# Two-layer feature-interaction kernel: a reordered prologue, and h spread by sixteen SBUF-to-SBUF copies instead of through DRAM

## The chip, the cores and the metric

The kernel runs on one core of a Trainium2 chip. The metric is the device time of one execution in microseconds. Before the change it is 1387.57 us, the median of 3 runs (1387.03 to 1389.08).

## What is computed

There are 512 samples of 64 features with 64 embedding entries each, all in float32. Two layers follow each other. Each multiplies every feature of the input x with every feature of the running h, entry by entry, and mixes the 4096 products with a weight matrix:

```python
x0 = x[:, :, None, :]
h = x
xs = []
for W, b in ((W1, b1), (W2, b2)):
    z = (x0 * h[:, None, :, :]).reshape(b_, f0 * f0, d)
    h = jax.nn.relu(jnp.einsum('oc,bcd->bod', W, z) + b[None, :, None])
    xs.append(h)
pooled = jnp.sum(jnp.concatenate(xs, axis=1), axis=2)
return pooled @ Wfc.T + bfc
```

## The kernel before

The batch is cut into 32 pairs. A pair is two halves of 8 samples, so one row of a pair has W = 1024 columns (512 a half). VectorE (DVE) and GpSimd (POOL) make the products z, TensorE (PE) multiplies them with the weights and sums them in PSUM: layer 1 in acc1, layer 2 in acc2.

The work of a pair is in units. In layer 1 the product of x with itself is symmetric, so it takes 4 units and one "diagonal" piece (zd, from diag0 and diag1); layer 2 takes 8 units. A unit is four chunks, and a chunk is one 128 x 1024 tile of products. For a chunk PE runs two matmuls (one a half), which stand in the trace as four records. A pair is then 12 x 4 + 1 = 49 chunks.

For each unit ScalarE (ACT) copies one row slot of x into a PSUM buffer, operand (line 288). DVE multiplies three of the four chunks (two in every fourth unit) by it (line 384), and POOL the others, from SBUF (line 428). z is a ring of four units: the maker of unit n waits until PE has used unit n - 4.

The loop runs in steps. Step s holds layer 1 of pair s + 1 (units 0 to 3), its diagonal, and layer 2 of pair s (units 4 to 11). Layer 2 needs h of the pair: after the diagonal ACT makes h1, 64 features of each half on 64 partitions, from acc1 (line 304). The products of layer 2 want h in another place: hrep has on each of the 128 partitions the four features that this partition is multiplied with, for both halves, 16 KB a partition and 2.1 MB in all. hrep has two buffers, one per parity of the pair.

Before the change h goes there through DRAM. ACT's queue stores h1 with four DMAs into a scratch tensor h_scratch (lines 312 and 314). SP's queue then loads hrep from it with three DMAs, to partitions 0 to 104, 105 to 119 and 120 to 127 (line 224).

SP's queue is written out by hand and waits in order. In step s it loads the diagonal's operands of pair s + 2, then the eight x slots of pair s + 2. Each slot waits until DVE and POOL have made one of the units 4 to 11 of step s. The load of hrep for pair s + 1 comes behind the eighth slot, so behind the making of unit 11. DVE and POOL wait for it before unit 4 of step s + 1, with the four layer-1 units of step s + 1 in between.

Weights of layer 1 come as two arrays w1 and w1t that DVE adds in place. In the prologue they come in two parts (columns 0 to 3, line 390, and the rest, line 399), and w1t lies for that time in the last buffer of z. PE starts layer 1 of pair 0 with unit 0, chunk by chunk, and starts unit 1 when the second sum is done.

Of the kernel before, what the change touches and what calls it, by code (L numbers as in the profile page):

```python
# [33 lines left out]
P = 128  # L34
FEAT = 64
# [10 lines left out]
MAIN = MATCH * (NBLK // 2 - 1)  # L46
SPARE = MATCH * (NBLK // 2)
NSPARE = P - SPARE
# [5 lines left out]
KS = NBLK // 2 - 1  # L54

ORDER = [MATCH] + 2 * list(range(MATCH))
HROWS = (1 + MATCH + KS) * BLK

# [6 lines left out]
V_CHUNKS = (3, 2, 3, 3)  # L67
DMA = 16


def partition_features():

    feats = np.zeros((P, SLOTS), np.int64)
    hblk = np.zeros(P, np.int64)
    four = np.arange(BLK)
    for n in range(MATCH):
        for k in range(1, KS + 1):
            p = n * KS + k - 1
            feats[p] = np.concatenate([(n + 2 * k) % MATCH * BLK + four, n * BLK + four])
            hblk[p] = (n + k) % MATCH  # L80
        feats[MAIN + n] = np.concatenate([MATCH * BLK + four, n * BLK + four])
        hblk[MAIN + n] = n
    for s in range(NSPARE):
        one, two = ORDER[s] * BLK, ORDER[s + NSPARE] * BLK
        feats[SPARE + s] = [one, one + 1, two, two + 1, one + 2, one + 3, two + 2, two + 3]
        hblk[SPARE + s] = MATCH
    return feats, hblk


def feature_order():  # L90

    return np.array([ORDER[r // BLK] * BLK + r % BLK for r in range(FEAT)])


def build(nc, x, xp, w1, w1t, w2, bias, wfc, bfc, out):
    with ExitStack() as ctx:
# [23 lines left out]
        w1t_s = z[:, RING - 1].rearrange("p c t -> p (c t)")[:, 0:(C1 + 1) * FEAT].rearrange(  # L120
# [7 lines left out]
        h_dram = nc.dram_tensor("h_scratch", [2, HROWS, W], F32, kind="Internal").ap()  # L128

        weights_loaded = sem("weights_loaded")  # L130
        w1_loaded = sem("w1_loaded")
        w1_summed = sem("w1_summed")
        w2_loaded = sem("w2_loaded")
        w1_rest_loaded = sem("w1_rest_loaded")
# [14 lines left out]
        h1_stored = sem("h1_stored")  # L149
# [8 lines left out]
        SLOT_DMAS, DIAG_DMAS, STORE_DMAS, H_DMAS, W_DMAS = 1, 4, 4, 3, 3  # L158
# [37 lines left out]
        def rows(tensor, index, row, dims, run_rows=1):  # L196
            whole = tensor[index]
            return bass.AP(tensor=whole.tensor, offset=whole.offset + row * W,
                           ap=[[step * W, n] for step, n in dims] + [[1, run_rows * W]])

        @block.sync
        def _(sp):
# [30 lines left out]


            load_slot(0, 0, BLK)
            load_slot(0, 0, 0)
            sp.dma_start(w1s[:, 0:BLK, :], w1[:, 0:BLK, :]).then_inc(w1_loaded, DMA)
            sp.dma_start(w1t_s[:, 0:BLK, :], w1t[:, 0:BLK, :]).then_inc(w1_loaded, DMA)
            for slot in range(1, BLK):
                load_slot(0, 0, slot)  # L240
            load_slot(0, 0, BLK + 1)
            sp.dma_start(w1s[:, BLK:, :], w1[:, BLK:, :]).then_inc(w1_rest_loaded, DMA)
            sp.dma_start(w1t_s[:, BLK:, :], w1t[:, BLK:, :]).then_inc(w1_rest_loaded, DMA)
            for slot in range(BLK + 2, SLOTS):
                load_slot(0, 0, slot)
            load_diag(0)
            sp.dma_start(bias_s[:, :], bias).then_inc(weights_loaded, DMA)
            sp.dma_start(wfc_s[:, :, :], wfc).then_inc(weights_loaded, DMA)
            sp.dma_start(bfc_s[:, :], bfc).then_inc(weights_loaded, DMA)
            for slot in range(SLOTS):  # L250
                load_slot(1, 1, slot)
            sp.dma_start(w2s[:, :, :], w2).then_inc(w2_loaded, DMA)
            sp.wait_ge(zd_ready, 1)
            load_diag(1)
            load_h(0, 0, STORE_DMAS * DMA, None)
            def step(s, parity, half):
                if is_last(s):
                    return
                stored, before = value((s + 2) * (STORE_DMAS * DMA)), value(number(s, 0))
                if fixed(s) and s + 2 >= PAIRS:  # L260
                    load_h(s + 1, 1 - parity, stored, before)
                    return
# [10 lines left out]
                load_h(s + 1, 1 - parity, stored, before)  # L273
# [8 lines left out]
        def _(act):  # L282
# [8 lines left out]
            def pool_rows(layer, g, h, done):  # L291
                for b in range(TILE_B):
# [5 lines left out]
            def layer1_end(g, parity, half):  # L298

                act.wait_ge(zd_used, g + 1)  # L300
                if not (fixed(g) and g == 0):
                    act.wait_ge(h1_stored, g * (STORE_DMAS * DMA))
                    act.wait_ge(h1_pooled, g)
                act.activation(h1[:, :], acc1[:, :], ACT.Relu, bias=bias_s[:, 0:1]  # L304
                               ).then_inc(h1_ready, 1)
                act.wait_ge(h1_ready, g + 1)

                if not (fixed(g) and g < 2):
                    act.wait_ge(h_loaded[parity], half * (H_DMAS * DMA))
# [7 lines left out]
                pool_rows(0, g, h1, h1_pooled)  # L317
# [10 lines left out]

            for b in range(BLK):
                act.wait_ge(xb_loaded[0][b], SLOT_DMAS * DMA)  # L330
                fill(-1, b, BLK + b, 0)
            act.wait_ge(weights_loaded, W_DMAS * DMA)

            def step(s, parity, half):
                last = is_last(s)
                for i in range(first_unit(s), UNITS):
                    if i < ONE:
# [3 lines left out]
                        if fixed(s) and s == 0 and i == BLK - 2:  # L341
                            layer1_end(0, 0, 0)
# [10 lines left out]
                    if i == ONE + BLK and not last:  # L353
                        layer1_end(s + 1, 1 - parity, half + (1 if parity else 0))
# [11 lines left out]
        def chunks(i):  # L366

            return V_CHUNKS[i % BLK]

# [7 lines left out]
        def _(dve):  # L377
            def make(s, i, parity):
                n, (place, buffer) = number(s, i), at(s, i)
                if not (fixed(n) and n < RING):  # L380
# [6 lines left out]


            dve.wait_ge(w1_loaded, 2 * DMA)
            dve.tensor_tensor(w1s[:, 0:BLK, :], w1s[:, 0:BLK, :], w1t_s[:, 0:BLK, :], ALU.add  # L390
                              ).then_inc(w1_summed, 1)
            dve.wait_ge(operand_ready, 1)
            many = chunks(0)
            for a in range(many):
                dve.wait_ge(x_first[a], SLOT_DMAS * DMA)
                dve.tensor_tensor(z[:, 0, a, :], xs[:, 0, a, :], operand[0][:, :], ALU.mult  # L396
                                  ).then_inc(zv_ready if a == many - 1 else zv_first, 1)
            dve.wait_ge(w1_rest_loaded, 2 * DMA)
# [186 lines left out]
```

## Time and profile before

| | us |
|---|---|
| median of 3 runs | 1387.57 |
| the profiled execution, its own time | 1388.64 |
| its span, first to last instruction | 1386.8 |
| PE busy in it | 1356.8 |
| DVE, POOL, ACT busy | 1180.0, 1189.4, 546.8 |

The profiled execution has 1.8 us outside its span and is 1.1 us above the median. PE's mean granted clock was 0.993 of full speed. PE's busy time counts a matmul from its start to its modelled end.

### The profile page before, as it was taken

To read this page: it belongs to the slowest core of one execution; us is meant where nothing else is said; L and a number is where in the kernel's file an instruction comes from. 1 tells how busy PE (TensorE), PEld (TensorE's weight loads), DVE (VectorE), ACT (ScalarE), POOL (GpSimd) and SP (SyncE) were. 2 spreads that over 40 slices of the span, in tenths; PEclk is the share of its full clock that TensorE was granted. 3 is DMA by queue.
4 is the path that set the end of the run, shared out by engine and by line. 5 is a ranking of instruction groups with operands and counts; after the bars stand their busy time and mean duration, and the time that the engine had idled before them with its cause. 6 is when DMAs were issued, how large, how long until landed. Compare 5 with 4: busy or idle time off the path is not lost.

```text
span 1386.8 us, 18961 instructions
## 1 busy us (share of the span) xinstructions
PE 1356.8 (98%) x6276; PEld 484.4 (35%) x6276; DVE 1180.0 (85%) x389; ACT 546.8 (39%) x1427; POOL 1189.4 (86%) x420
## 2 busy tenths in 40 slices
PE   5799999999999999999999999999999999999998
PEld 1233333333333333333333333333333333333332
DVE  7588988888988889888889888888888888888875
ACT  2334344434344344344344444343443443443432
POOL 6588989888888889898889898988888888888983
PEclk9899999999999999999999999999999999999999
DMA  9656655655656666566566556566566555565520
GB/s 349 166 165 188 195 168 171 181 168 177 200 158 181 173 171 192 182 172 181 155 191 191 172 171 185 160 178 200 165 173 180 179 177 186 169 185 161 162 72 1
DMA packets 59269, 240.95 MB, mean 174 GB/s; under 512 B 9718, under 2 KB 9974, under 8 KB 55030
## 3 DMA queue, kind: packets, MB, share of 16 engines
q1 hardware_dynamic: 51446, 228.69, 55.8%
q10 hardware_dynamic: 7808, 12.07, 3.0%
q8 instruction: 9, 0.15, 0.0%
q14 instruction: 6, 0.05, 0.0%
HBM read 228.66 MB, written 12.06 MB: 174 GB/s over the span
## 4 chain that ended last, share of the span: by engine, by line
PE 96%; DMA 2%; DVE 1%; SPq 0%; ACT 0%; ACTq 0%; issue 0%
PE acc L477 96%; DMA hrep<-h_scratch 1%; DMA z<-w1t 1%; DVE z L384 0%; DVE w1s L399 0%; SPq L213 0%; ACT h L324 0%; DMA h_scratch<-h 0%; ACTq L312 0%; SPq L224 0%; PE acc L530 0%; ACTq L314 0%; DVE pooled L417 0%; ACT h L304 0%; ACT h L359 0%
## 5 line engine op out<-in xcount | busy, mean ns | idle before, releaser
L477 PE MATMUL acc<-z,w2s 128*64 128x512 f32 x4096 | 889.1, 594 | 10.4 <-DVE z L384 7.8
L384 DVE TENSOR_TENSOR z<-hrep,operand 128x3072 f32<-128x3072 f32 (+1 forms) x256 | 779.7, 3085 | 135.8 <-DMA hrep<-h_scratch 77.2
L428 POOL TENSOR_TENSOR z<-hrep,xs 128x1024 f32<-128x1024 f32 (+1 forms) x256 | 742.1, 2927 | 107.0 <-PE acc L477 61.8
L288 ACT COPY operand<-xs 128x1024 f32<-128x1024 f32 x384 | 386.2, 1014 | 656.7 <-DVE z L384 375.9
L477 PEld LDWEIGHTS acc<-z,w2s 128*64 128x64 f32 x4096 | 315.9, 137 | 578.2 <-issue 565.4
L477 PE MATMUL acc<-z,w1s 128*64 128x512 f32 x2048 | 450.0, 597 | 15.6 <-DVE z L396 8.0
L428 POOL TENSOR_TENSOR z<-xs 128x1024 f32<-128x1024 f32 (+1 forms) x128 | 372.7, 2933 | 73.9 <-PE acc L477 62.6
L384 DVE TENSOR_TENSOR z<-xs,operand 128x2048 f32<-128x2048 f32 (+1 forms) x127 | 391.4, 3085 | 47.0 <-ACT operand L288 36.9
L477 PEld LDWEIGHTS acc<-z,w1s 128*64 128x64 f32 x2048 | 158.4, 138 | 300.9 <-issue 291.8
L294 ACT ACTIVATE h<-h 128x64 f32<-128x64 f32 x256 | 61.7, 243 | 77.6 <-issue 77.6
L324 ACT ACTIVATE h<-acc,bias_s 128x64 f32<-128x64 f32 x248 | 73.9, 322 | 12.8 <-PE acc L477 12.8
L436 POOL TENSOR_TENSOR zd<-diag 96x1024 f32<-96x1024 f32 x32 | 76.0, 2375 | 0.0
L324 ACT ACTIVATION_READ_ACCUMULATOR h<-acc,bias_s (+1 forms) x248 | 53.2, 215 | 0.0
L304 ACT ACTIVATE h<-acc,bias_s 128x512 f32<-128x512 f32 x32 | 22.0, 688 | 70.8 <-PE acc L477 70.8
L294 ACT ACTIVATION_READ_ACCUMULATOR h<-h (+1 forms) x256 | 47.9, 187 | 0.0
L477 PE MATMUL acc<-zd,w1s 96*64 96x512 f32 x128 | 33.3, 592 | 0.0
L477 PEld LDWEIGHTS acc<-zd,w1s 96*64 96x64 f32 x128 | 9.9, 138 | 17.6 <-issue 17.6
L417 DVE TENSOR_REDUCE pooled<-h 128x8 f32<-128x512 f32 x1 | 0.7, 686 | 10.6 <-ACT h L359 10.6
L359 ACT ACTIVATE h<-acc,bias_s 128x512 f32<-128x512 f32 x1 | 0.7, 687 | 17.5 <-PE acc L477 17.5
L399 DVE TENSOR_TENSOR w1s<-w1s,z 128x832 f32<-128x832 f32 x1 | 4.4, 4354 | 3.4 <-DMA z<-w1t 3.4
L390 DVE TENSOR_TENSOR w1s<-w1s,z 128x256 f32<-128x256 f32 x1 | 0.4, 426 | 6.3 <-DMA z<-w1t 6.3
L396 DVE TENSOR_TENSOR z<-xs,operand 128x1024 f32<-128x1024 f32 x3 | 3.6, 1219 | 0.1
(8 smaller groups left out, 3.5 us busy)
## 6 DMA issues: line engine op xcount, KB each, us to landing
xs<-xp SPq DMA_DIRECT2D x256, 512.0 KB, 3.3
hrep<-h_scratch SPq DMA_DIRECT2D x32, 1680.0 KB
diag<-x SPq DMA_DIRECT2D x64, 256.0 KB, 3.8
diag<-x SPq DMA_DIRECT2D x64, 128.0 KB, 3.6
h_scratch<-h ACTq DMA_DIRECT2D x64, 128.0 KB
hrep<-h_scratch SPq DMA_DIRECT2D x32, 240.0 KB
hrep<-h_scratch SPq DMA_DIRECT2D x32, 128.0 KB
h_scratch<-h ACTq DMA_DIRECT2D x64, 56.0 KB
```

The source lines that it names most:

```text
L288: act.copy(operand[at(s, i)[1]][:, :], xs[:, x_parity, slot, :]).then_inc(operand_ready, 1)
L294: last = act.activation(h2[:, cols], h[:, cols], ACT.Copy, accum_out=pooled[:, layer, g, b:b + 1])
L304: act.activation(h1[:, :], acc1[:, :], ACT.Relu, bias=bias_s[:, 0:1]).then_inc(h1_ready, 1)
L324: last = act.activation(h2[:, cols], acc2[:, cols], ACT.Relu, bias=bias_s[:, 1:2], accum_out=pooled[:, 1, g, b:b + 1])
L359: act.activation(h2[:, :], acc2[:, :], ACT.Relu, bias=bias_s[:, 1:2]).then_inc(h2_last, 1)
L384: dve.tensor_tensor(z[:, place, 0:many, :], vectors(s, i, parity, 0, many), operand[buffer][:, :].unsqueeze(1).broadcast_to((P, many, W)), ...
L396: dve.tensor_tensor(z[:, 0, a, :], xs[:, 0, a, :], operand[0][:, :], ALU.mult).then_inc(zv_ready if a == many - 1 else zv_first, 1)
L399: dve.tensor_tensor(w1s[:, BLK:, :], w1s[:, BLK:, :], w1t_s[:, BLK:, :], ALU.add).then_inc(w1_summed, 1)
L417: dve.tensor_reduce(pooled[:, 1, PAIRS - 1, :], h2[:, :].rearrange("p (b d) -> p b d", d=EMB), mybir.AxisListType.X, ALU.add).then_inc(h2_ ...
L428: pool.tensor_tensor(z[:, place, lo:BLK, :], vectors(s, i, parity, lo, BLK), xs[:, x_parity, slot, :].unsqueeze(1).broadcast_to((P, BLK - ...
L436: pool.tensor_tensor(zd[:, :], diag0[:, :], diag1[:, :], ALU.mult).then_inc(zd_ready, 1)
L477: mm = pe.matmul(acc[h * FEAT:(h + 1) * FEAT, :], weights[0:count], values[:, h * T:(h + 1) * T], start=first, stop=last)
```

## The change

Three things change together.

The first is the way of h. The partitions are renumbered so that partition 16 k + c holds block c, for k from 0 to 7. Each group of 16 partitions then wants the same thing, all 64 features of a half, four a partition. SP's queue copies it straight from h1 with one DMA for each of the 8 groups and 2 halves: 16 DMAs of 128 KB from 64 partitions to 16, in pieces of 2 KB. The stores on ACT's queue and the scratch tensor are gone. The place in SP's order stays, behind the eighth slot. ACT may overwrite h1 only when the copies of the pair before have landed.

The second is the prologue. w1 and w1t come in four parts, mixed with the x slots; w1t lies in hrep's second buffer, and ACT copies parts 1 to 3 of it to PSUM before DVE adds them. PE takes the first 16 chunks in the order in which they come to be, DVE and POOL make them in other shares, and they are summed in acc2 instead of acc1, so that layer 1 of pair 1 can start in acc1 without waiting for h1 of pair 0. The biases are loaded on ACT's queue. w2 comes in two parts, the second behind the first spread of h.

The third is small: the wait of PE for h1 in step 0 moves from unit 0 to unit 4.

```diff
+def partition(c, k):
+    return NBLK * k + c
...
-            def load_h(g, parity, stored, made):
-                sp.wait_ge(h1_stored, stored)
+            def spread_h(g, parity, ready, made):
+                sp.wait_ge(h1_ready, ready)
                 if not (fixed(g) and g < 2):
                     sp.wait_ge(zv_ready, made)
                     sp.wait_ge(zg_ready, made)
-                for lo, hi, row, dims in ((0, MAIN, 2 * BLK, [[BLK, MATCH], [BLK, KS]]),
-                                          (MAIN, SPARE, BLK, [[BLK, MATCH]]),
-                                          (SPARE, P, 0, [[0, NSPARE]])):
-                    sp.dma_start(hrep[lo:hi, parity, :, :].rearrange("p b t -> p (b t)"),
-                                 rows(h_dram, parity, row, dims, BLK)
-                                 ).then_inc(h_loaded[parity], DMA)
+                for h in range(HALVES):
+                    for k in range(SHARE):
+                        sp.dma_start(hrep[partition(0, k):partition(0, k) + NBLK, parity, :,
+                                          h * T:(h + 1) * T],
+                                     h1[h * FEAT:(h + 1) * FEAT, :]
+                                     ).then_inc(h_loaded[parity], DMA)
...
-            sp.dma_start(w2s[:, :, :], w2).then_inc(w2_loaded, DMA)
+            sp.dma_start(w2s[:, 0:W2_FIRST, :], w2[:, 0:W2_FIRST, :]).then_inc(w2_loaded, DMA)
             sp.wait_ge(zd_ready, 1)
             load_diag(1)
-            load_h(0, 0, STORE_DMAS * DMA, None)
+            spread_h(0, 0, 1, None)
+            sp.dma_start(w2s[:, W2_FIRST:, :], w2[:, W2_FIRST:, :]).then_inc(w2_rest_loaded, DMA)
...
-            def layer1_end(g, parity, half):
+            def layer1_relu(g, parity, spread_before):
                 act.wait_ge(zd_used, g + 1)
                 if not (fixed(g) and g == 0):
-                    act.wait_ge(h1_stored, g * (STORE_DMAS * DMA))
+                    act.wait_ge(h_loaded[1 - parity], spread_before)
                     act.wait_ge(h1_pooled, g)
...
-                act.activation(h1[:, :], acc1[:, :], ACT.Relu, bias=bias_s[:, 0:1]
+                acc = acc2 if fixed(g) and g == 0 else acc1
+                act.activation(h1[:, :], acc[:, :], ACT.Relu, bias=bias_s[:, 0:1]
                                ).then_inc(h1_ready, 1)
...
-                for h in range(HALVES):
-                    cols = slice(h * T, (h + 1) * T)
-                    act.dma_start(h_dram[parity, 0:FEAT, cols], h1[h * FEAT:(h + 1) * FEAT, :]
-                                  ).then_inc(h1_stored, DMA)
-                    act.dma_start(h_dram[parity, FEAT:HROWS, cols],
-                                  h1[h * FEAT + BLK:h * FEAT + BLK + KS * BLK, :]
-                                  ).then_inc(h1_stored, DMA)
...
             pe.wait_ge(w1_summed, 1)
-            for i in range(ONE):
-                if i == 1:
-                    pe.wait_ge(w1_summed, 2)
-                use(-1, i)
+            first_use(0, 0)
+            first_use(0, 1)
+            pe.wait_ge(w1_summed, 2)
+            first_use(1, 0)
+            first_use(0, 2)
+            first_use(0, 3).then_inc(z_used, 1)
...
             diagonal(0)
...
-                    if i == 0:
+                    if i == 0 and not (fixed(s) and s == 0):
                         pe.wait_ge(h1_ready, s + 1)
```

The first place is SP's queue from the loads of pair 1 to the first hrep. In the rows xs are the x slots, diag the diagonal's operands, w the weights of layer 2. Before:

```order
L213 DMA xs<-xp 128x1024 x8
L252 DMA w2s<-w 128x2048
L231 DMA diag<-x 64x1024
L232 DMA diag<-x 32x1024
L231 DMA diag<-x 64x1024
L232 DMA diag<-x 32x1024
L224 DMA hrep<-h_scratch 105x1x4096
L224 DMA hrep<-h_scratch 15x4096
L224 DMA hrep<-h_scratch 8x4096
```

And with the change:

```order
L205 DMA xs<-xp 128x1024 x8
L251 DMA w2s<-w 128x512
L224 DMA diag<-x 64x1024
L225 DMA diag<-x 32x1024
L224 DMA diag<-x 64x1024
L225 DMA diag<-x 32x1024
L216 DMA hrep<-h 16x4x512 x16
L255 DMA w2s<-w 128x1536
```

Three quarters of w2 moved from ahead of the first spread to behind it, and the three loads became sixteen copies.

The second place is SP's queue in the loop, around the spread, with the eighth slot ahead of it and the register work of the next step (ISA) behind it. Before:

```order
L213 ISA
L213 DMA xs<-xp 128x1024
L224 DMA hrep<-h_scratch 105x1x4096
L224 DMA hrep<-h_scratch 15x4096
L224 DMA hrep<-h_scratch 8x4096
L205 ISA x2
```

And with the change:

```order
L205 ISA
L205 DMA xs<-xp 128x1024
L216 DMA hrep<-h 16x4x512 x16
L197 ISA x2
L224 ISA
```

The spread stays where the load stood; nothing moved past it.

The third place is ACT from its first operand copy to the sums that it makes of h1 (the row with pooled). Before:

```order
L288 COPY operand<-xs 128x1024 x7
L304 ACTIVATE h<-acc,bias_s 128x512
L312 DMA h_scratch<-h 64x512
L314 DMA h_scratch<-h 28x512
L312 DMA h_scratch<-h 64x512
L314 DMA h_scratch<-h 28x512
L294 ACTIVATE h,pooled<-h 128x64 x8
```

And with the change:

```order
L289 COPY operand<-xs 128x1024 x2
L334 COPY acc<-hrep 128x256
L289 COPY operand<-xs 128x1024
L334 COPY acc<-hrep 128x256
L289 COPY operand<-xs 128x1024
L334 COPY acc<-hrep 128x320
L289 COPY operand<-xs 128x1024 x2
L309 ACTIVATE h<-acc,bias_s 128x512
L289 COPY operand<-xs 128x1024 x2
L296 ACTIVATE h,pooled<-h 128x64 x8
```

h1 of pair 0 is made one operand copy earlier (after the sixth instead of the seventh), its four stores are gone, and three copies of w1t to PSUM stand between the first operands.

## Rows read from the trace of the kernel before

**Rows 1.** The page, part 1: busy us (share of the span) and instructions

```profile
PE 1356.8 (98%) x6276; PEld 484.4 (35%) x6276; DVE 1180.0 (85%) x389; ACT 546.8 (39%) x1427; POOL 1189.4 (86%) x420
```

**Rows 2.** Chain that ended last, prologue and loop: start us, us, what

```profile
5.15 8.69 DMA z<-w1t
...
13.87 4.29 DVE w1s L399
...
20.56 13.77 PE acc L477 x52
...
34.36 0.70 ACT h L304
...
35.08 0.51 ACTq L312
...
38.08 2.08 DMA h_scratch<-h
...
41.81 12.38 DMA hrep<-h_scratch
...
57.72 1292.14 PE acc L477 x6008
```

**Rows 3.** Windows of the span: from:to, length, busy, granted clock, DMA share, GB/s

```profile
0.00:8.00 8.00, 0.00 (x0) 0.02 (x1) 1.69 (x3) 2.30 (x2) 0.20 (x4) 1.00 0.78 285
8.00:21.00 13.00, 6.14 (x18) 1.81 (x20) 9.43 (x5) 3.05 (x3) 10.47 (x4) 0.91 1.03 364
21.00:33.00 12.00, 12.00 (x48) 4.13 (x46) 11.48 (x5) 3.05 (x3) 10.73 (x4) 0.82 1.03 396
...
57.70:1381.80 1324.10, 1321.51 (x6136) 473.19 (x6136) 1146.59 (x375) 530.66 (x1396) 1157.35 (x405) 1.00 0.58 170
```

**Rows 4.** Timeline, PE, layer 2 of two pairs: start us, us, engine, line, operation

```profile
691.26 27.65 PE L477 MATMUL acc<-z,w2s 128*64 128x512 f32 x128
...
733.33 7.05 PE L477 MATMUL acc<-z,w2s 128*64 128x512 f32 x32
```

**Rows 5.** Timeline, DVE, units 4 to 11 in step 0 and two middle steps

```profile
54.22 24.07 DVE L384 TENSOR_TENSOR z<-hrep,operand 128x3072 f32<-128x3072 f32 x8 [9.11 <-DMA hrep<-h_scratch]
...
725.24 17.55 DVE L384 TENSOR_TENSOR z<-hrep,operand 128x3072 f32<-128x3072 f32 x6 [2.84 <-DMA hrep<-h_scratch]
...
766.84 12.08 DVE L384 TENSOR_TENSOR z<-hrep,operand 128x3072 f32<-128x3072 f32 x4 [2.38 <-DMA hrep<-h_scratch]
```

**Rows 6.** Timeline, SP's queue, the hrep loads of the same steps

```profile
78.70 1.86 SPq L224 DMA_DIRECT2D hrep<-h_scratch  x3
...
709.26 1.88 SPq L224 DMA_DIRECT2D hrep<-h_scratch  x3
...
751.33 1.88 SPq L224 DMA_DIRECT2D hrep<-h_scratch  x3
```

**Rows 7.** Waits of DVE: waiter <- waited for: us in all, times, longest

```profile
DVE z L384 <- DMA hrep<-h_scratch: 77.2, 30, 9.1
...
DVE z L384 <- PE acc L477: 50.6, 58, 3.5
```

**Rows 8.** Last hrep load, alone on the DMA engines: issue, its windows, DVE behind it

```profile
1326.82 1.84 SPq L224 DMA_DIRECT2D hrep<-h_scratch  x3
...
1328.50:1334.60 6.10, 6.10 (x30) 2.15 (x28) 4.87 (x3) 2.77 (x3) 5.27 (x2) 1.00 0.98 295
1334.60:1338.20 3.60, 3.60 (x20) 1.35 (x18) 3.52 (x2) 1.02 (x1) 3.60 (x2) 1.00 0.61 87
...
1340.12 5.55 DVE L384 TENSOR_TENSOR z<-hrep,operand 128x3072 f32<-128x3072 f32 x2 [0.62 <-DMA hrep<-h_scratch]
```

**Rows 9.** Window of ACT's first stores of h1, 64 partitions to DRAM

```profile
36.20:37.00 0.80, 0.80 (x6) 0.28 (x4) 0.08 (x1) 0.00 (x0) 0.80 (x1) 1.00 0.95 200
```

**Rows 10.** Line 224 and line 312, one DMA issue: ns min/median/max

```profile
L224 SPq DMA_DIRECT2D hrep<-h_scratch x96: 282/558/976, 40.2 to 1328.4; - x96
...
L312 ACTq DMA_DIRECT2D h_scratch<-h x64: 452/453/1568, 35.1 to 1324.2; - x64
```

More of the change, by code:

```diff
@@ L52 @@
 C2 = SLOTS * BLK
[L54 to L59 removed]
+SHARE = P // NBLK
 ONE, TWO = BLK, SLOTS
@@ L75, in partition_features @@
     four = np.arange(BLK)
[L76 to L86, printed above, removed]
+    for c in range(MATCH):
+        for k in range(SHARE):
+            one, two = ((c + k) % MATCH, (c - k) % MATCH) if k else (MATCH, c)
+            feats[partition(c, k)] = np.concatenate([one * BLK + four, two * BLK + four])
+            hblk[partition(c, k)] = c
+    for k in range(SHARE):
+        one, two = 2 * k * BLK, (2 * k + 1) * BLK
+        feats[partition(MATCH, k)] = [one, one + 1, two, two + 1, one + 2, one + 3, two + 2, two + 3]
+        hblk[partition(MATCH, k)] = MATCH
     return feats, hblk
-def feature_order():
-    return np.array([ORDER[r // BLK] * BLK + r % BLK for r in range(FEAT)])
 def build(nc, x, xp, w1, w1t, w2, bias, wfc, bfc, out):
@@ L194, in build @@
         block = ctx.enter_context(nc.Block())
[L196 to L199, printed above, removed]
         @block.sync
@@ L258, in step @@
                     return
-                stored, before = value((s + 2) * (STORE_DMAS * DMA)), value(number(s, 0))
+                ready, before = value(s + 2), value(number(s, 0))
                 if fixed(s) and s + 2 >= PAIRS:
-                    load_h(s + 1, 1 - parity, stored, before)
+                    spread_h(s + 1, 1 - parity, ready, before)
                     return
@@ L331, in _ @@
                 fill(-1, b, BLK + b, 0)
-            act.wait_ge(weights_loaded, W_DMAS * DMA)
+                if b > 0:
+                    lo, hi = W1_PARTS[b]
+                    act.wait_ge(w1_loaded[b], 2 * DMA)
+                    act.wait_ge(w1_summed, b)
+                    act.copy(w1t_p[:, 0:hi - lo, :], w1t_s[:, lo:hi, :]).then_inc(w1t_copied, 1)
             def step(s, parity, half):
@@ L500, in diagonal, with first_use @@
                 pe.wait_ge(zd_ready, g + 1)
-                chunk(acc1, w1s[0:DIAG, C1], zd[:, :], False, True).then_inc(zd_used, 1)
-            pe.wait_ge(w1_summed, 1)
-            for i in range(ONE):
-                if i == 1:
-                    pe.wait_ge(w1_summed, 2)
-                use(-1, i)
+                acc = acc2 if fixed(g) and g == 0 else acc1
+                chunk(acc, w1s[0:DIAG, C1], zd[:, :], False, True).then_inc(zd_used, 1)
+            def first_use(i, a):
+                mine = first_chunks(i)
+                if a not in mine:
+                    pe.wait_ge(zg_ready, a + 1 if i == 1 else i + 1)
+                elif a == mine[-1]:
+                    pe.wait_ge(zv_ready, i + 1)
+                else:
+                    pe.wait_ge(zv_first, sum(len(first_chunks(k)) - 1 for k in range(i))
+                               + mine.index(a) + 1)
+                return chunk(acc2, w1s[:, i * BLK + a], z[:, i, a, :], i == 0 and a == 0, False)
+            pe.wait_ge(w1_summed, 1)
+            first_use(0, 0)
[4 more added lines that the diff above has]
+            first_use(0, 3).then_inc(z_used, 1)
+            first_use(1, 1)
+            first_use(1, 2)
+            first_use(1, 3).then_inc(z_used, 1)
+            pe.wait_ge(w1_summed, 3)
+            first_use(2, 2)
+            first_use(2, 3)
+            first_use(2, 0)
+            first_use(2, 1).then_inc(z_used, 1)
+            pe.wait_ge(w1_summed, 4)
+            first_use(3, 3)
+            first_use(3, 0)
+            first_use(3, 1)
+            first_use(3, 2).then_inc(z_used, 1)
             diagonal(0)
```

160 lines of the change are left out of this document (91 added, 69 removed).

## The prediction

> **What bounds the kernel now.** I read busy times first: PE is busy 98% of the span, DVE and POOL 85 and 86% [rows 1]. A share of 98% does not say where the rest goes, so the chain of waits came next. It shows a prologue of hand-overs and then one stretch of PE from 57.72 us on, 1292 us long, 93% of the span [rows 2]. In the window from there to the last layer-2 matmul PE is busy 1321.5 of 1324.1 us at a granted clock of 1.00 [rows 3]. So the loop is PE's. One pair takes 733.33 - 691.26 = 42.07 us [rows 4], 0.859 us for each of its 49 chunks, and 32 pairs are 1346.2 us. The profiled execution takes 1388.64, so at most 42.4 us lie outside matmuls at that pace, nearly all before 57.72 us. The change leaves the chunks as they are. It can win in the prologue, and it can lose the whole loop if something other than PE comes to set the 42.07 us.
>
> **The second ring.** There is a candidate. Unit 4 of a step needs hrep; SP starts the way to the next hrep only when unit 11 is made. That closes a ring: DVE makes units 4 to 11, h travels, DVE makes units 4 to 11 of the next step. Its first part shows best in step 0, where DVE comes late and never waits for PE: it starts at 54.22, works 24.07 us [rows 5], and the first load is issued at 78.70 [rows 6], 24.48 us after the start. So h may travel 42.07 - 24.48 = 17.6 us, from SP's first issue to DVE's start, before this ring overtakes PE. In the middle of the run it travels 725.24 - 709.26 = 16.0 and 766.84 - 751.33 = 15.5 us [rows 5, 6]. DVE waits 77.2 us for hrep in all, and 50.6 us for PE [rows 7]: the second sum says that PE still holds DVE back, so the ring is covered, by 1.6 to 2.1 us. If that cover is gone, each further microsecond is paid in some 30 steps.
>
> **The spread in the loop.** It removes the four stores on ACT's queue, about 0.5 us each [rows 10]. ACT is busy 39% of the span [rows 1]; this is worth nothing in the loop. It puts 16 copies where three loads stood. An issue costs 0.45 to 0.56 us by the two nearest rows [rows 10], so sixteen take 7 to 9 us of SP, and behind them on SP is only the next diagonal load, which waits for POOL anyway. The issues run while the first copies move, so the transfer decides.
>
> The transfer is 2.1 MB in both cases. The load of before, alone on the DMA engines, goes from issue at 1326.82 to DVE's start at 1340.12: 13.3 us, of which the first 1.7 move nothing, 9.7 move data and 1.9 pass until DVE starts [rows 8]. In the loop it takes 15.5 to 16.0, so 2.2 to 2.7 more, with x slots still on the engines. A source in SBUF seems to start sooner: the store issued at 35.08 [rows 2] moves data from 36.2 [rows 9], 1.1 us, so 0.6 saved. The spread's own data may then take 9.7 + 0.6 + 1.6 to 2.1 = 11.9 to 12.4 us before PE is uncovered, a rate of 170 to 176 GB/s.
>
> No row shows a copy from SBUF to SBUF. The bounds:
> - Fast end: 396 GB/s, the loads of the prologue [rows 3]. That is 5.3 us, and then SP's 7 to 9 us of issues decide; still covered.
> - The source: the stores that read the same 64 partitions in the same pieces of 2 KB run at 200 GB/s with the engines 95% busy [rows 9]: 10.5 us, covered by 1.4 to 1.9 us.
> - Slow end: the last part of the load of before goes to 15 and then to 8 partitions, at 87 GB/s with 61% busy [rows 8], where the part that goes to 105 ran at 295. Each of the sixteen copies goes to 16 partitions. At 87 GB/s the spread takes 24.1 us, 12 us too long.
>
> The rate needed lies between. I take 180 GB/s, 11.7 us. Source, piece size and even shares are those of the store row. The slow row ends a queue: an engine that has finished there finds no more work, while in sixteen copies on end it goes on to other partitions while its neighbours finish, so that neighbouring copies overlap. I can't show that overlap, and a rate some 5% lower than I take it uncovers the ring.
>
> The Trainium skill speaks against the change here. "SBUF — State Buffer", section "Door 1: The DMA port swizzle", says that a transfer's rate goes by the number of SBUF ports that its partitions reach and gives 104 GB/s for partitions 0 to 15 at 1 MiB; the section "Can I just issue two DMAs to hit both halves?" says that two transfers to different halves ran only 6% faster than one, that is, one after the other. The slow row, 87 GB/s into 15 and 8 partitions, agrees with the first. By both rules the spread would take 20.2 us (an estimate from that page), about 8 us over the 12.1 in the middle of what is covered, 30 times over, and the kernel would take some 1630 us. It is the mechanism of the second rival below (one copy at a time), at a milder price.
>
> **The prologue.** Before, the first hrep waits for a row of things: w1t until 13.84, its sum of 4.29 us, PE until 34.33, h1, its stores until 40.16, the load until 54.19 and DVE's first unit, and PE goes on at 57.72 [rows 2]. After the change:
> - Loads of pair 0 and its weights are 5.2 MB. The first 8 us bring 2.3 MB and then 364 GB/s hold [rows 3]: in at 16 us. DVE then still has about six of its eleven chunks, 1.09 us each (24.07 us for 22 [rows 5]), and a sum: to 23 or 24 us, PE behind it to 26.
> - h1 of pair 0 stands on ACT behind the sixth operand copy, which needs the sixth slot of pair 1. 9.1 MB lie on the queue up to there, so 26.3 us; with the copy and the 0.70 us of the activation [rows 2], 28 us instead of 35.06. The wait on PE for h1 at pair 1's unit 0 goes with the second accumulator.
> - The copies stand on SP's queue behind all that was loaded before. By 33 us the windows sum to 11.8 MB [rows 3]; 0.8 MB of w2 now stand behind the spread, 2 us at 396 GB/s. The data of the spread start at 31.
> - 11.7 us of transfer, 1.9 to DVE's start, 3.5 for its first unit: PE starts layer 2 at 48 instead of 57.72. PE has pair 1's layer 1 done by about 44, so this wait stays the last one.
>
> That is 9.6 us. I take 8: w1t's way over PSUM adds three ACT copies in front of DVE's sums, and the idle wait before layer 2 is kept, with its slow restart. The rest of w2 (0.8 MB, 2 us behind the spread) is wanted two units later, 6.9 us, so it costs nothing; without that cover, 1 or 2 us.
>
> The sum: 1388.64 - 8 + 0 in the loop = 1380.6 for a profiled execution; the median of the runs stands 1.1 lower, so about 1380.
>
> **Rivals.**
> - *The ring decides, by a little.* The copies overlap only in part, 140 to 170 GB/s. At 155 the data take 13.5 us, 1.4 over 12.1, times 30 = 42, and the prologue wins 6 to 7: about 1423; at 145, about 1453. For it: the 87 GB/s row and a cover of only 2 us. Against it: nothing but the store row and the argument on overlap. It decides from 12.4 us of data on; the prologue's gain pays for about 0.25 us more.
> - *One copy at a time.* The copies don't overlap: 87 GB/s, 24.1 us, 12 over, 360 us more and no gain in front: about 1750. For it: two successive copies in the slow row did not gain from each other. Against it: two copies are a short test.
> - *The prologue gives back what it wins*, or the ring is uncovered by a quarter of a microsecond: h1 later than 31 us, or the first spread as slow as the load was. Then 1385 to 1390.
>
> **How the numbers follow.** Hidden spread with the prologue's gain 0.48 (1376 to 1384 on its own); the ring by a little 0.32; one at a time 0.10; nothing left 0.10. A measurement of this kernel can tell about 0.2%, 2.8 us, from no change. So faster 0.48, same 0.10, slower 0.42. The forecast is the likeliest case, 1380. The range goes from 1375 to 1440: above it lie the copies that go one at a time and the slowest fifth of the second case, below it a prologue that wins more than 12 us.
>
> **What would show it.** Right: PE's stretch of 128 layer-2 records starts near 48 us, a pair takes 42.07 us, DVE waits for PE in the loop as before, and SP's first copy to DVE's unit 4 takes under 17.6 us. Wrong: a pair longer than 42.07 us, PE waiting for DVE at unit 4 in every step, DVE's waits for PE gone, and windows of the spread under 170 GB/s. If PE starts layer 2 later than 55 us, the prologue's part is wrong.

## The result and the profile after

The changed kernel takes 1400.78 us, the median of 4 runs (1397.07 to 1401.88). Beside them the kernel before took 1387.66 (4 runs, 1387.03 to 1389.08). The ratio is 1.009, with an interval of 1.0077 to 1.0103: slower by 0.9%, inside the range, on the other side of no change than the forecast of 1380. The profiled execution takes 1401.76, 13.1 us more than the profiled 1388.64 of before.

The busy times come first again: the page's busy us with shares of the span, and its shares of the chain that ended last.

```profile
PE 1362.0 (97%) x6276; PEld 464.9 (33%) x6276; DVE 1157.9 (83%) x396; ACT 545.3 (39%) x1430; POOL 1183.9 (85%) x420
...
PE 62%; DVE 13%; SPq 9%; DMA 8%; issue 7%; ACT 0%; DVEq 0%; ACTq 0%
```

The first line hides the loss: PE is still busy 97% of the span [rows 1]. The second shows it. Before, one stretch of PE alone was 93% of the span [rows 2]; now 38% of the chain lies outside PE, on SP's issues, on DMAs and on DVE. The waits name the place (waiter <- waited for: us in all, times, longest):

```profile
DVE z L393 <- DMA hrep<-h: 202.4, 31, 8.4
...
DVE z L393 <- PE acc L502: 7.4, 2, 6.9
```

DVE waited 77.2 us for hrep and 50.6 us for PE [rows 7]. Now it waits 202.4 us for hrep, once in each of 31 steps, and 7.4 us for PE. PE no longer holds DVE back; the ring of DVE and h sets the pace. Two steps of it in the timeline (start us, us, engine; in brackets the idle time ahead and what ended it), with the first step and the thirty-first:

```profile
47.52 20.81 DVE L393 TENSOR_TENSOR z<-hrep,operand 128x3072 f32<-128x3072 f32 x7 [8.29 <-DMA hrep<-h]
...
732.65 24.07 DVE L393 TENSOR_TENSOR z<-hrep,operand 128x3072 f32<-128x3072 f32 x8 [8.01 <-DMA hrep<-h]
...
776.61 15.35 DVE L393 TENSOR_TENSOR z<-hrep,operand 128x3072 f32<-128x3072 f32 x5 [7.90 <-DMA hrep<-h]
...
1331.72 24.07 DVE L393 TENSOR_TENSOR z<-hrep,operand 128x3072 f32<-128x3072 f32 x8 [6.31 <-DMA hrep<-h]
...
713.25 10.85 SPq L216 DMA_DIRECT2D hrep<-h  x16
...
757.33 10.42 SPq L216 DMA_DIRECT2D hrep<-h  x16
...
736.06 27.69 PE L502 MATMUL acc<-z,w2s 128*64 128x512 f32 x128 [1.64 <-DVE z L393]
```

DVE starts unit 4 at 732.65, its eight units take 24.07 us, and SP issues the first copy at 757.33, 24.68 us after the start. DVE's next start is 776.61: h travels 19.3 us. Over thirty steps (1331.72 - 47.52) / 30 = 42.81 us a pair, which leaves 42.81 - 24.68 = 18.1 us for h on average, 0.7 more than the 17.4 that 42.07 us of PE leave. PE now waits for DVE ahead of layer 2.

The windows of the spread (from:to, length, busy of the engines, granted clock, DMA share, GB/s), each from 3 to 13 us behind a first issue, in step 0 and in two middle steps:

```profile
75.00:85.00 10.00, 10.00 (x50) 4.05 (x48) 8.77 (x3) 6.47 (x20) 10.00 (x4) 1.00 1.09 155
716.25:726.25 10.00, 10.00 (x50) 3.29 (x48) 8.39 (x3) 6.30 (x20) 9.43 (x4) 1.00 1.09 135
760.33:770.33 10.00, 10.00 (x48) 3.30 (x46) 8.38 (x3) 6.37 (x20) 9.34 (x4) 1.00 1.09 136
```

The DMA engines are busy all the time and move 135 to 155 GB/s. The same windows of 28 of the 32 spreads give 131 to 188, on average 148 GB/s.

The prologue, in the chain of waits (start us, us, what) and in the timeline:

```profile
40.98 6.52 DMA hrep<-h
47.52 3.36 DVE z L393
51.02 123.82 PE acc L502 x568
...
28.42 1.02 ACT L289 COPY operand<-xs 128x1024 f32<-128x1024 f32 x1 [5.38 <-DMA xs<-xp]
29.37 0.68 ACT L309 ACTIVATE h<-acc,bias_s 128x512 f32<-128x512 f32 x1
...
30.08 11.51 SPq L216 DMA_DIRECT2D hrep<-h  x16
...
46.03 1.03 PE L502 MATMUL acc<-zd,w1s 96*64 96x512 f32 x4
```

h1 is made at 30.05 instead of 35.06, and PE starts layer 2 at 51.02 instead of 57.72 [rows 2]: 6.7 us won. From there to the end of the span are 1399.9 - 51.02 = 1348.9 us; before they were 1386.8 - 57.72 = 1329.1. The loop lost 19.8 us, and 19.8 - 6.7 = 13.1 is the whole difference.

### The profile page after: what moved, and what is told of

It is laid out like the page before. It is cut to its first block, busy times and chain, and to the rows that moved or that the text cites. A ratio compares the mean times of both kernels' runs of the same rounds, so it can differ in the third digit from the quotient of the medians.

```text
span 1399.9 us, 19225 instructions
## 1 busy us (share of the span) xinstructions
PE 1362.0 (97%) x6276; PEld 464.9 (33%) x6276; DVE 1157.9 (83%) x396; ACT 545.3 (39%) x1430; POOL 1183.9 (85%) x420
## 4 chain that ended last, share of the span: by engine, by line
PE 62%; DVE 13%; SPq 9%; DMA 8%; issue 7%; ACT 0%; DVEq 0%; ACTq 0%
PE acc L502 62%; DVE z L393 13%; SPq L216 8%; DMA hrep<-h 7%; DMA xs<-xp 1%; SPq L205 1%; ACT h L317 0%; SPq L230 0%; SPq L229 0%; SPq L225 0%; SPq L224 0%; PE acc L583 0%; DVEq L391 0%; DVE pooled L441 0%; ACT h L364 0%
## 5 line engine op out<-in xcount | busy, mean ns | idle before, releaser
L393 DVE TENSOR_TENSOR z<-hrep,operand 128x3072 f32<-128x3072 f32 (+1 forms) x256 | 770.4, 3082 | 212.9 <-DMA hrep<-h 202.4
L502 PEld LDWEIGHTS acc<-z,w2s 128*64 128x64 f32 x4096 | 302.9, 137 | 607.2 <-issue 566.3
L393 DVE TENSOR_TENSOR z<-xs,operand 128x3072 f32<-128x3072 f32 x124 | 375.0, 3082 | 6.3 <-DMA xs<-xp 4.3
L452 POOL TENSOR_TENSOR z<-xs 128x1024 f32<-128x1024 f32 x124 | 359.7, 2941 | 7.7 <-PE acc L502 4.1
L502 PEld LDWEIGHTS acc<-z,w1s 128*64 128x64 f32 x2048 | 152.2, 138 | 304.2 <-issue 296.3
L468 POOL TENSOR_TENSOR z<-xs 128x1024 f32<-128x1024 f32 (+1 forms) x4 | 11.5, 2902 | 9.3 <-DMA xs<-xp 9.3
L411 DVE TENSOR_TENSOR z<-xs,operand 128x1024 f32<-128x1024 f32 x11 | 12.9, 1216 | 0.3 <-DMA xs<-xp 0.2
## 6 DMA issues: line engine op xcount, KB each, us to landing
w2s<-w SPq DMA_DIRECT2D x1, 256.0 KB, 17.1
```

What stands on the lines that cost most here:

```text
L393: dve.tensor_tensor(z[:, place, 0:many, :], vectors(s, i, parity, 0, many), operand[buffer][:, :].unsqueeze(1).broadcast_to((P, many, W)), ...
L411: dve.tensor_tensor(z[:, i, a, :], xs[:, 0, a, :], operand[at(-1, i)[1]][:, :], ALU.mult).then_inc(zv_ready if a == chunks_here[-1] else z ...
L452: pool.tensor_tensor(z[:, place, lo:BLK, :], vectors(s, i, parity, lo, BLK), xs[:, x_parity, slot, :].unsqueeze(1).broadcast_to((P, BLK - ...
L468: pool.tensor_tensor(z[:, i, lo:hi, :], xs[:, 0, lo:hi, :], xs[:, 0, BLK + i, :].unsqueeze(1).broadcast_to((P, hi - lo, W)), ALU.mult).the ...
L502: mm = pe.matmul(acc[h * FEAT:(h + 1) * FEAT, :], weights[0:count], values[:, h * T:(h + 1) * T], start=first, stop=last)
```

## The experiments

The theory after the result: the ring sets the loop, and its way of h is too long because each of the sixteen copies goes to 16 adjacent partitions and moves at about 148 GB/s. Rivals: the sixteen issues on SP (10.4 to 10.9 us) are what takes too long; something in the new prologue, not the spread, slows the loop; the copies follow each other without any overlap. The expectations go by 134 GB/s, the rate in one step. Times are medians with their lowest and highest run; each ratio is to runs of the kernel before on the same chip (medians 1387.63, 1387.93 and 1388.21 for the three chips used).

**1. The spread alone**, in the kernel before with its own prologue: line 224's loads and the stores of lines 312 and 314 give way to the sixteen copies, and the partitions are renumbered.

```diff
...
-            load_h(0, 0, STORE_DMAS * DMA, None)
+            spread_h(0, 0, 1, None)
...
```

> The prologue, PE's first order and the weight loads are those of the kernel before; only the way of h (renumbered partitions, sixteen copies) is that of the changed kernel. Theory A, the ring (DVE's units 4 to 11, 24.7 us, and the way of h, 18.1 us in the changed kernel, together overtake PE's 42.07 us): the loop loses all of its 20 us here too, and the first h gains 1 to 3 us, so 1404 to 1407 us. Rival, the loss comes from the reordered prologue or from its second accumulator: 1385 to 1388 us.

Measured: 1408.09 us (1401.12 to 1411.89, 6 runs), ratio 1.0137 (1.0115 to 1.0159). The waits and the timeline:

```profile
DVE z L356 <- DMA hrep<-h: 215.4, 32, 12.6
...
54.36 24.07 DVE L356 TENSOR_TENSOR z<-hrep,operand 128x3072 f32<-128x3072 f32 x8 [12.64 <-DMA hrep<-h]
...
57.86 4.54 PE L449 MATMUL acc<-z,w2s 128*64 128x512 f32 x10 [7.70 <-DVE z L356]
```

The time is a microsecond above the expected range. The spread alone brings the whole loss of the loop, 20.5 us against before. In the prologue it wins nothing: PE starts layer 2 at 57.86, as before. There it stands behind all of w2, as the load of before did.

**2. The prologue alone**: the reordered prologue, with the layout of before and h through DRAM.

```diff
...
-            spread_h(0, 0, 1, None)
+            load_h(0, 0, STORE_DMAS * DMA, None)
...
```

> The reordered prologue with h still through DRAM, partitions numbered as before. Theory A: the loop stays PE's, 42.07 us a pair, DVE waits for hrep about 2.5 us a step as before; h1 of pair 0 comes 5 us earlier and so does PE's start on layer 2, so 1381 to 1384 us. Rival, the prologue costs the loop something: over 1387 us.

Measured: 1384.41 us (1382.33 to 1386.19, 8 runs), ratio 0.9975 (0.9965 to 0.9985), 0.4 us above the expected range. In the chain of waits the long stretch of PE is back, and it begins 3.9 us earlier:

```profile
50.28 3.37 DVE z L423
53.78 1292.09 PE acc L532 x6008
```

1292.09 us are the 1292.14 of before [rows 2]. So the prologue does nothing to the loop, and that rival falls. It is worth 3.2 us by itself. The 6.7 us of the changed kernel need the spread as well: it makes the first way of h 2.5 us shorter (h1 at 30.26 and DVE at 50.28 here, 30.05 and 47.52 there).

**3. Every eighth partition**: the changed kernel with block c of group k on partition 8 c + k. The sixteen copies have the same source, size and issues, but each goes to 16 partitions that lie eight apart.

```diff
 def partition(c, k):
-    return NBLK * k + c
+    return SHARE * c + k
...
-                        sp.dma_start(hrep[partition(0, k):partition(0, k) + NBLK, parity, :,
+                        sp.dma_start(hrep[partition(0, k):P:SHARE, parity, :,
```

> The changed kernel with one thing else: partition 8 c + k holds block c, so each of the sixteen copies writes every eighth partition instead of 16 adjacent ones. Source, bytes, pieces, number and order of the copies are the same. Theory A1, the copies are slow (134 GB/s with the DMA engines fully busy) because 16 adjacent partitions are written at a time: the data run at about 200 GB/s, the way of h falls from 18.1 to 13 to 15 us, a pair takes 42.07 us, 1377 to 1381 us. Rival A2, the source (64 partitions), the 2 KB pieces or the issues of 0.66 us set the rate: the way of h stays near 18 us and the time at 1399 to 1402 us.

Measured: 1377.49 us (1375.61 to 1379.2, 5 runs), ratio 0.9929 (0.9916 to 0.9941). The timeline, a window of the spread, the waits, and the time from the issue of a copy to its landing, here and then in the changed kernel:

```profile
740.60 10.68 SPq L216 DMA_DIRECT2D hrep<-h  x16
...
753.88 5.64 DVE L393 TENSOR_TENSOR z<-hrep,operand 128x3072 f32<-128x3072 f32 x2 [0.15 <-PE acc L502]
...
722.59 27.66 PE L502 MATMUL acc<-z,w2s 128*64 128x512 f32 x128
...
764.65 25.91 PE L502 MATMUL acc<-z,w2s 128*64 128x512 f32 x119
...
744.00:752.00 8.00, 8.00 (x40) 3.11 (x38) 6.77 (x3) 3.71 (x8) 8.00 (x3) 1.00 0.80 207
...
DVE z L393 <- PE acc L502: 69.9, 88, 1.1
DVE z L393 <- DMA hrep<-h: 8.8, 5, 6.6
...
DMA to landing us min/median/max: 2.5/3.4/5.6
...
DMA to landing us min/median/max: 3.3/6.1/9.6
```

The issues take as long as before, 10.7 us, and yet h is there within 13.3 us of the first of them, before DVE has room for unit 4: DVE waits 0.15 us, and for PE. A pair takes 764.65 - 722.59 = 42.06 us again. The copies move at 207 GB/s with the engines 80% busy, where 16 adjacent partitions took 109% for 135 in one step and 148 on average. So neither the source of 64 partitions nor SP's issues made the copies slow; their destinations did. The issues are the next limit: 16 x 131 KB in 10.7 us are 196 GB/s, and the engines keep up with them: a copy lands 3.4 us after its issue in the median, 6.1 in the changed kernel. The version beats both kernels.

**4. The spread earlier**: the changed kernel with the spread between the fifth and the sixth slot on SP's queue.

```diff
                 for slot in range(SLOTS):
+                    if slot == BLK + 1:
+                        spread_h(s + 1, 1 - parity, ready, before)
...
                     load_slot(s + 2, parity, slot)
-                spread_h(s + 1, 1 - parity, ready, before)
```

> The changed kernel with the spread in the loop moved in SP's order from behind the eighth x slot to behind the fifth, so that it doesn't wait for unit 11. The copies are unchanged. Theory A: the ring is cut, since the way of h starts about three units (10 us) earlier; 1379 to 1384 us, if the slots 5 to 7, which now wait behind 10.6 us of issues, still come in time. Rival, the copies slow the loop by something other than their place in the ring (for instance by what they take from the x loads): 1395 us or more.

Measured: 1484.9 us (1483.56 to 1492.35, 5 runs), ratio 1.0711 (1.069 to 1.0732). A clear miss. The waits and the timeline:

```profile
ACT operand L290 <- DMA xs<-xp: 585.0, 126, 15.8
...
DVE z L394 <- ACT operand L290: 279.1, 31, 11.5
...
DVE z L394 <- DMA hrep<-h: 12.2, 2, 10.7
...
749.88 10.66 SPq L216 DMA_DIRECT2D hrep<-h  x16
760.79 1.51 SPq L205 DMA_DIRECT2D xs<-xp  x3
...
733.58 24.07 DVE L394 TENSOR_TENSOR z<-hrep,operand 128x3072 f32<-128x3072 f32 x8
757.57 3.36 DVE L394 TENSOR_TENSOR z<-xs,operand 128x3072 f32<-128x3072 f32 x1
771.52 8.82 DVE L394 TENSOR_TENSOR z<-xs,operand 128x2048 f32<-128x2048 f32 x3 [10.60 <-ACT operand L290]
780.25 12.07 DVE L394 TENSOR_TENSOR z<-hrep,operand 128x3072 f32<-128x3072 f32 x4
```

The ring is cut as expected: DVE hardly waits for hrep (12.2 us in two waits). But three x slots now stand behind the sixteen copies and are issued at 760.79, while DVE wants one of them, by way of ACT's copy, for its second layer-1 unit at 760.9. It waits 10.60 us, and this pair takes 780.25 - 733.58 = 46.67 us. Over thirty steps (1417.08 - 49.67) / 30 = 45.58 us. The wait has not gone; it has moved to the loads that were passed. The expectation did not count them.

**5. The same partitions twice**: the two loops of the spread swapped, so that the two halves of a group, which go to the same 16 partitions, follow each other.

```diff
-                for h in range(HALVES):
-                    for k in range(SHARE):
+                for k in range(SHARE):
+                    for h in range(HALVES):
```

> The changed kernel with its sixteen copies in another order: the two halves of h go to the same 16 partitions one right after the other, then the next 16. Adjacent partitions as in the change. Question: does the 134 GB/s of the changed kernel contain overlap of neighbouring copies, which go to different partitions there? If yes (theory A1a), neighbours that write the same partitions cannot overlap and the rate falls to about 110 GB/s or less: data 19 us, way of h about 21.5 us, a pair about 46 us, 1490 to 1520 us. If no (A1b: every copy runs alone at its own rate), nothing changes: 1399 to 1402 us.

Measured: 1492.67 us (1489.97 to 1494.51, 4 runs), ratio 1.0758 (1.0742 to 1.0774). Two windows, each again 3 to 13 us behind a first issue:

```profile
718.87:728.87 10.00, 10.00 (x48) 3.30 (x46) 8.53 (x3) 6.48 (x20) 9.92 (x4) 1.00 1.09 121
764.28:774.28 10.00, 10.00 (x48) 3.30 (x46) 8.39 (x3) 6.32 (x20) 9.35 (x4) 1.00 1.09 122
```

Nothing but the order of the copies differs, and the rate falls to 123 GB/s on average over 28 spreads, from 148. DVE's starts, the first at 51.96 and the thirty-first at 1418.35, are 45.55 us apart, so h travels 45.55 - 24.68 = 20.9 us. So neighbouring copies do overlap when they go to different partitions. In this order only every second neighbour shares its partitions: a copy of 131 KB takes 0.89 us at 148 GB/s and 1.07 at 123. With every neighbour on the same partitions it would take 1.25 us, or 105 GB/s (an estimate that gives each such neighbour the same cost). The theory without any overlap falls, and so does the overlap that the prediction hoped for. The new order also lets neighbours read different halves of h1, where they read the same half before; no run separates that.

**6. Neighbours in the two halves of the partitions**: the groups in the order 0, 4, 1, 5, 2, 6, 3, 7.

```diff
-                    for k in range(SHARE):
+                    for k in (0, 4, 1, 5, 2, 6, 3, 7):
```

> The changed kernel with the sixteen copies in the order of groups 0, 4, 1, 5, 2, 6, 3, 7 for each half of h, so that a copy and the next one write partitions 64 apart. A1a: neighbours already differ in the changed kernel, so at most a little faster, 1390 to 1401 us. A1b: nothing changes, 1399 to 1402 us. Rival A1c, neighbours overlap fully only when they lie in different halves of the partitions: data at 180 to 200 GB/s, way of h 14 to 15.5 us, a pair 42.07 us, 1378 to 1382 us.

Measured: 1404.78, 1384.26, 1407.21 and 1408.11 us, with no interval. The profiled run is the first; 29 windows like those above average 147 GB/s there, the changed kernel's 148. What made one of four runs 20 us faster no trace shows, so this is inconclusive. In the run that has a trace, a neighbour in the other half is worth nothing.

**7. Two queues**: ACT's queue issues groups 4 to 7 from the second spread on, behind its operand copy for unit 0, and SP's the others.

```diff
-                    for k in range(SHARE):
+                    for k in range(SHARE if fixed(g) and g == 0 else SHARE // 2):
...
+                        if i == 0 and not (fixed(s) and s == 0):
+                            spread_rest(s, parity)
```

> The changed kernel with eight of the sixteen copies in the loop (groups 4 to 7) issued on ACT's queue, behind its operand copy for unit 0, about one unit ahead of SP's eight. Issue time is halved. If the engines work through one copy at a time whatever the queue, the data still run at about 134 GB/s, but start some 3 us earlier, so the way of h counted from SP's first issue is about 15 us and the loop is PE's: 1379 to 1384 us. If two queues let copies to different partitions overlap, the windows show 180 to 200 GB/s and the way of h falls to 12 us, at the same time of the kernel. Rival, ACT's 5 us of issues delay its operand copies so that DVE waits for operand: over 1390 us.

Measured: 1383.45 us (1381.42 to 1384.28, 4 runs), ratio 0.9962 (0.9947 to 0.9977). The timeline:

```profile
746.93 5.10 SPq L216 DMA_DIRECT2D hrep<-h  x8
...
739.83 5.11 ACTq L318 DMA_DIRECT2D hrep<-h  x8
...
762.93 17.54 DVE L408 TENSOR_TENSOR z<-hrep,operand 128x3072 f32<-128x3072 f32 x6 [2.87 <-DMA hrep<-h]
```

The window is from 9 to 13 us behind SP's first issue:

```profile
756.00:760.00 4.00, 4.00 (x22) 1.54 (x20) 3.92 (x2) 4.00 (x14) 4.00 (x3) 1.00 1.08 134
```

Eight copies start 7.1 us earlier than SP could issue them, and from SP's first issue h needs 16.0 us, under 17.4; DVE waits 57.8 us for PE, and the loop is PE's again. But from the first issue of either queue it is 23.1 us: the head start pays, and nothing here shows that two queues carry the copies faster than one. In the window only SP's copies are left on the engines, and they move 134 GB/s. The windows ahead of it go up to 210, but x slots are loaded in them too.

**8. Every eighth partition, and the first spread on two queues**: experiment 3, with the second half of the first spread issued on ACT's queue.

```diff
-                for h in range(HALVES):
+                for h in range(1 if fixed(g) and g == 0 else HALVES):
...
+                            for k in range(SHARE):
+                                act.dma_start(hrep[partition(0, k):P:SHARE, 0, :, T:2 * T],
+                                              h1[FEAT:2 * FEAT, :]).then_inc(h_loaded[0], DMA)
```

> The copies to every eighth partition (as in the run that had 1377.5 us), and the first spread alone split over two queues: SP issues the copies of one half of h, ACT those of the other behind its operand copy for unit 3. Issues there took 10.7 us on one queue. Expected: the first hrep 2 to 4 us earlier, so that PE goes from layer 1 of pair 1 to layer 2 without waiting 1.5 us: 1375 to 1377.5 us, 0 to 2 us better than one queue. Rival, the DMA engines still have the loads ahead of it, so nothing changes: 1377 to 1379 us.

Measured: 1382.19 us (1381.44 to 1384.22, 5 runs), ratio 0.9963 (0.9949 to 0.9976): a miss, slower than experiment 3. SP was done with its eight issues sooner, so it issued the rest of w2 at 35.14 instead of 41.10, into the spread. The first way of h took 17.95 us (29.99 to 47.94) instead of 15.75 (30.33 to 46.08), and PE's layer 2 began at 51.44 instead of 49.58. It was also slower at first. Here are PE's first layer 2 and the window behind its start, and then the same layer 2 in experiment 3:

```profile
51.44 29.39 PE L506 MATMUL acc<-z,w2s 128*64 128x512 f32 x128 [4.45 <-DVE z L397]
...
51.50:60.00 8.50, 8.50 (x32) 3.25 (x34) 8.50 (x4) 5.40 (x20) 8.50 (x4) 0.80 0.56 186
...
49.58 27.69 PE L502 MATMUL acc<-z,w2s 128*64 128x512 f32 x128 [1.47 <-DVE z L393]
```

PE had waited 4.45 us, and the granted clock behind that was 0.80 of full speed on average, so part of the stretch ran at the lower of the two levels (1.2 GHz, not 2.4). The layer took 29.39 us; in experiment 3, after a wait of 1.47 us, it took 27.69.

**9. Experiment 3 again**, on the chip of the next two.

> The copies to every eighth partition, one queue, once more, beside the next two on one chip. Expected: 1375 to 1380 us again, the way of h 13.3 us in every step.

Measured: 1378.28 us (1377.18 to 1379.33, 5 runs), ratio 0.9933 (0.9919 to 0.9946). The first way of h is 15.7 us again (31.59 to 47.26), not 13.3. h1 comes 1.26 us later than in experiment 3, and layer 2 starts at 50.76: two executions of the same kernel can differ by that much there.

**10. Experiment 8 with the rest of w2 held back** until the first spread has landed.

```diff
+            sp.wait_ge(h_loaded[0], H_DMAS * DMA)
             sp.dma_start(w2s[:, W2_FIRST:, :], w2[:, W2_FIRST:, :]).then_inc(w2_rest_loaded, DMA)
```

> As the run with the first spread on two queues, but SP waits until that spread has landed before it issues the rest of w2 and the next diagonal. There the first way of h grew from 15.7 to 17.9 us. Theory: it grew because the rest of w2, no longer behind all sixteen issues, took the DMA engines from ACT's copies; then the first way of h is 13 to 15.5 us here and the time is 0 to 2 us under that of one queue, 1374 to 1378 us. Rival: two queues slow the copies by themselves, then 17 us or more and 1380 to 1384 us as before.

Measured: 1377.65 us (1377.47 to 1379.08, 5 runs), ratio 0.9932 (0.9918 to 0.9945). The rest of w2 goes out at 45.62, the first way of h takes 15.1 us (30.49 to 45.62), and PE starts layer 2 at 49.12, after a wait of 1.73 us. The window of experiment 8 again:

```profile
51.50:60.00 8.50, 8.50 (x42) 3.41 (x40) 8.50 (x3) 5.29 (x20) 8.50 (x5) 1.00 0.80 254
```

Layer 2 starts 2.3 us earlier than in experiment 8, and at the full clock its first part takes 1.7 us less. That is the 4.0 us between the two profiled executions (1381.44 and 1377.47). So what SP sent into the spread, the rest of w2 first of all, explains that miss; the next diagonal, which is held back with it, was not taken apart from it. Against experiment 9 the second queue wins nothing that can be measured.

**11. Every second partition**: group k on every second one of 32 partitions.

```diff
-    return NBLK * k + c
+    return 2 * c + k % 2 + 2 * NBLK * (k // 2)
```

> The changed kernel with a third numbering: each copy writes every second of 32 partitions. Source, bytes, pieces and order as in the change. If what counts is how many groups of four neighbouring partitions a copy writes (4 in the change, 8 here, 16 with every eighth), with two engines to a group here: 180 to 205 GB/s, the way of h 13.3 to 15 us, 1376 to 1381 us. If a copy must be spread over all partitions to run faster, the way of h stays over 17 us and the time over 1395 us.

Measured: 1377.75 us (1376.41 to 1379.73, 4 runs), ratio 0.9929 (0.9914 to 0.9945). A window of the spread:

```profile
744.00:748.00 4.00, 4.00 (x22) 1.59 (x19) 2.85 (x2) 2.03 (x2) 4.00 (x2) 1.00 1.05 218
```

The same time as with every eighth. It is not the distance over the whole array that helps; two apart are enough.

## Why the prediction was wrong

**What bounds the kernel, and the ring: right.** The loop was PE's with a second ring close under it. Step 0 gave 24.48 us from DVE's start to the first issue; the changed kernel has 24.68 in all steps but the first and the last two. The threshold was 17.4 to 17.6 us, and at 18.1 the loop is 42.81 us a pair, 0.7 more. Thirty times 0.7 are 21; 19.8 were lost.

**The spread: here it failed.** The step was "I take 180 GB/s, 11.7 us", with the reason that "neighbouring copies overlap". The copies ran at 148 GB/s. An overlap there is, but it lifts the rate only from some 105 (the estimate of experiment 5) to 148, and it would have had to double the slow row's 87 [rows 8]. The choice went by the store row, 200 GB/s [rows 9], whose source and pieces the spread shares; experiment 3 shows that these do allow 207. What they don't share is the destination, and only the row that I set aside spoke of that. The text had it that each copy goes to 16 partitions, and still weighed source and piece size higher.

The Trainium skill's page "SBUF — State Buffer", section "Door 1: The DMA port swizzle", pointed the right way. Its table of ports puts 16 adjacent partitions on 4 ports, and 16 partitions that lie eight or two apart on 8 of them. That the rate rises with the ports agrees with the trace: 148 GB/s against 207 and 218. These two stand at what SP's issues allow, so no run here shows what 8 ports can carry. Its 104 GB/s for partitions 0 to 15 agrees with the 105 estimated in experiment 5 for copies without overlap. The 20.2 us that the prediction estimated from it were too long, since the copies do overlap.

**The other rival that won, and its price.** The case is "the ring decides, by a little", and its rate of 140 to 170 GB/s is the measured one. Its price was too high: at 148 GB/s the data take 14.2 us, 2.1 over 12.1, which would have been 63 us in thirty steps, and 19.8 were measured. The DMA packets of the changed kernel's trace show where the difference lies. On average over the 28 middle spreads the first packet of the copies starts 2.1 us behind the first issue, the last ends 17.1 behind it, and DVE starts 1.1 later. The data took 14.9 us, the first of them while the eighth slot is still on the engines, 3.2 more than the 11.7 of the sum. But what lies around them took 3.3, where 5.3 had been set aside: 3.3 to 3.8 ahead of the data for the start and the x slots, and 1.9 behind them.

That the time still lies inside the range is luck: by the rival's own price 148 GB/s would have given some 1444 us (1387.57 + 63 - 6.5, an estimate).

**The issues: too low.** Sixteen take 10.4 to 10.9 us, 0.66 each, not 7 to 9: an issue of this copy costs more than those of [rows 10]. With 16 adjacent partitions that is hidden behind the data; in experiment 3 the copies land as fast as they are issued, and the issues are most of the way of h there. The end of its 13.3 us is PE's doing.

**One copy at a time: no.** With every second neighbour on the same partitions the copies still moved 123 GB/s, and with all of them the estimate is 105, not 87. So the other half of the argument on the slow row held: it ended a queue, with engines 61% busy [rows 8], while the spread keeps them at 109%.

**The prologue: right, mis-sized.** 6.7 us against the 8 taken and 9.6 worked out. h1 came at 30.05 instead of 28, since the sixth slot of pair 1 let ACT's copy start only at 28.42. PE had finished pair 1's layer 1 at 47.1, not 44, and still had to wait. The first spread's way of 17.4 us (30.08 to 47.52) is only 0.8 longer than the working had it (28 to 44.6), so most of the 3 us that layer 2 starts late are h1's. Experiments 1 and 2 split the gain: 3.9 us are the prologue's own, and the rest needs both parts. With the faster spread of experiment 3 layer 2 starts at 49.58, 8.1 us earlier than before, and the forecast of 1380 would have held: 1377.49. Another 2.6 us came with that, which the prediction had kept as the "slow restart". PE's first layer 2 before, and the window of its start:

```profile
57.72 30.26 PE L477 MATMUL acc<-z,w2s 128*64 128x512 f32 x128 [7.81 <-DVE z L384]
...
57.70:61.20 3.50, 3.48 (x10) 1.14 (x12) 3.50 (x2) 2.32 (x3) 3.50 (x2) 0.50 0.45 150
```

After a wait of 7.81 us PE started at a granted clock of 0.50, the lower level, and took 30.26 us for the layer; in experiment 3 it took 27.69.

## What to carry to other kernels

When a transfer moves into a ring, work out how long it may take, and then cost it by a row that shares its destination partitions, not only its source and piece size. For copies from SBUF to SBUF choose the numbering of the partitions with the transfer in mind: sixteen that lie two or eight apart moved 40 to 50% faster than sixteen adjacent ones here, with SP's issues as their limit, and the renumbering cost the compute engines nothing. Before a step is moved ahead on a queue that goes in order, count what it passes and who waits for that: experiments 4 and 8 lost by it what the move had won.

## What was not expected of the hardware

- In the windows shown, sixteen copies of 128 KB to 16 adjacent partitions each kept the DMA engines 109% busy at 135 to 155 GB/s; to every eighth partition it was 207 GB/s at 80%, to every second 218 at 105%. The DMA engines' busy share does not tell how much they move.
- The order alone of the same sixteen copies changed their rate from 148 to 123 GB/s, and the kernel by 6.6% (1400.78 to 1492.67).
- SP needs 0.66 us for each issue of such a copy, also where the engines are idle a fifth of the time.
